# Segmented scans over pairs of rows in a graph network kernel

## The diff under test

Each source gets an even number of rows in the list, so that every pair of rows belongs to one source. The list grows to 412,672 rows, 3,224 per partition, and is filled beforehand: first rows of a pair with key -1, second rows with key -2. For each pair GpSimd computes `second`, the second row plus 0 or, where its key differs from the first row's, minus 3.4e38, and adds the first row to the second; VectorE takes the maximum of the first row and `second`. The 64 scans run over the pairs, at most 100 in a chunk. There are three input buffers in place of two. The load of `x` moves behind the third chunk's load, and the addition to `xs` behind GpSimd's pairs.

```diff
+RCOLS = -(-(E + N) // (2 * P)) * 2
+ROWS = P * RCOLS
+SJ = 200
+SFIRST, SLAST = 120, 104
+FILLN = RCOLS // 26
...
+            V.memset(fill[:, :, 0:A], 0.0)
+            V.memset(fill[:, 0:FILLN - 1:2, A:ROW], -1.0)
+            V.memset(fill[:, 1:FILLN:2, A:ROW], -2.0)
...
             sp.dma_start(comb.rearrange("(c p) k -> p c k", p=TP), comb_s[0:TP, :, :]).then_inc(p_comb, 16)
+            for k in range(26):
+                sp.dma_start(edge_view(by_src, 1)[:, k * FILLN * ROW:(k + 1) * FILLN * ROW],
+                             fill.rearrange("p j f -> p (j f)")).then_inc(s_init, 16)
...
+            link(V.tensor_scalar(local_i[:, :], cnt[:, :], 1.0, None, ALU.add))
+            link(V.tensor_scalar(local_i[:, :], local_i[:, :], 1, None, ALU.logical_shift_right))
+            V.tensor_scalar(evened[:, :], local_i[:, :], 2.0, None, ALU.mult).then_inc(n_cnt, 1)
...
             def scan_load(g, h):
                 at, n = SSTARTS[g], SSIZES[g]
-                if g >= 2:
-                    sp.wait_ge(c_scan, g - 1)
+                if g >= 3:
+                    sp.wait_ge(c_scan, g - 2)
...
             for g in range(SCHUNKS):
-                scan_load(g, g % 2)
-
+                scan_load(g, g % 3)
+                if g == 2:
+                    sp.wait_ge(s_xpad, 1)
+                    sp.dma_start(xs[:, 0:W - 1, :],
...
+            def add_pairs(g, h):
+                n = SSIZES[g] // 2
+                e = scan_in[h].rearrange("p (j f) -> p j f", f=ROW)
+                one, two = e[:, 1:2 * n:2, 0:A], e[:, 2:2 * n + 1:2, 0:A]
+                pool.wait_ge(c_ready, 2 * g + 1)
+                nc.gpsimd.tensor_tensor(second[:, 0:n, :], two, pen[g % 2][:, 0:n].unsqueeze(2).to_broadcast([P, n, A]),
+                                        ALU.add).then_inc(c_pair, 1)
+                pool.wait_ge(c_pair, 2 * g + 1)
+                nc.gpsimd.tensor_tensor(two, two, one, ALU.add).then_inc(c_pair, 1)
+
+            for g in range(SCHUNKS):
+                add_pairs(g, g % 3)
             pool.wait_ge(s_x, 32)
             pool.wait_ge(s_w, WLOAD)
             nc.gpsimd.tensor_tensor(xs[:, :, :], xs[:, :, :], b2_s[:, :].unsqueeze(1).to_broadcast([P, W, D]),
...
+            def pair_up(g, h):
+                n, v = SSIZES[g] // 2, g % 2
+                if g >= 2:
+                    dve.wait_ge(c_scan, g - 1)
+                dve.wait_ge(c_in[h], g // 3 * 32 + 32)
+                e = scan_in[h].rearrange("p (j f) -> p j f", f=ROW)
+                one, two = e[:, 1:2 * n:2, A], e[:, 2:2 * n + 1:2, A]
+                V.tensor_tensor(pen[v][:, 0:n], two, one, ALU.is_equal).then_inc(c_flag, 1)
+                V.tensor_tensor(flag[v][:, 0:n], one, e[:, 0:2 * n - 1:2, A], ALU.is_equal).then_inc(c_flag, 1)
...
+                V.tensor_scalar(pen[v][:, 0:n], pen[v][:, 0:n], -1.0, BIG, ALU.add, ALU.mult).then_inc(c_ready, 1)
...
             def scan(g, h):
...
+                dve.wait_ge(c_pair, 2 * g + 2)
                 e = scan_in[h].rearrange("p (j f) -> p j f", f=ROW)
...
+                one = e[:, 1:2 * n:2, 0:A]
+                V.tensor_tensor(one, one, second[:, 0:n, :], ALU.max).then_inc(c_ready, 1)
                 if g >= 2:
-                    dve.wait_ge(c_out[h], g // 2 * 16)
+                    dve.wait_ge(c_out[v], g // 2 * 16)
+                dve.wait_ge(c_ready, min(2 * g + 3, 2 * SCHUNKS))
                 for f in range(A):
...
+                        op = V.tensor_tensor_scan(scan_out[v][:, 0:n, at], ctl[v][:, 0:n], e[:, first:first + 2 * n - 1:2, f],
                                                   before_it, op0, op1)
                 op.then_inc(c_scan, 1)
 
+            pair_up(0, 0)
             for g in range(SCHUNKS):
-                scan(g, g % 2)
+                if g + 1 < SCHUNKS:
+                    pair_up(g + 1, (g + 1) % 3)
+                scan(g, g % 3)
```

More of the change, by code:

```diff
@@ L43 @@
 KP = SUPER * ST
-SJ = 191
-SFIRST, SLAST = 100, 160
+RCOLS = -(-(E + N) // (2 * P)) * 2
[3 more added lines that the diff above has]
+FILLN = RCOLS // 26
 SSIZES = [SFIRST] + [SJ] * 15 + [SLAST]
@@ L73 @@
 EPS = 1e-5
-assert sum(SSIZES) == COLS
+assert sum(SSIZES) == RCOLS and not any(n % 2 for n in SSIZES) and FILLN * 26 == RCOLS
 assert E % P == 0 and SUPER % 2 and SCHUNKS % 2 and STEPS * SW == W and RT % 2 == 0
@@ L77 @@
 assert LAG % 2 == 0 and P * LAG >= COLS - 1 + SW * P and LATE % 2
-assert MARK / LOW > 2 * (E + 1) / LOW + P
+assert MARK / LOW > 2 * (ROWS + 1) / LOW + P
 assert TP * TC == COLS and TP < P and HZ * 2 == W and BLOCKS % 2
@@ L110, in dram @@
             return nc.dram_tensor(name, shape, F32, kind="Internal").ap()
-        by_src = dram("by_src", (E + 2, ROW))
-        running = dram("running", (E + 1, D))
+        by_src = dram("by_src", (ROWS + 2, ROW))
+        running = dram("running", (ROWS // 2 + 1, D))
         correction = dram("correction", (NPAD, D))
@@ L122, in node_view, with edge_view @@
             return t.rearrange("(w l) f -> l w f", l=P)
-        def edge_view(t, first=0):
-            return t[first:first + E, :].rearrange("(p j) f -> p (j f)", p=P)
+        def edge_view(t, first=0, n=ROWS):
+            return t[first:first + n, :].rearrange("(p j) f -> p (j f)", p=P)
         ps = ctx.enter_context(nc.psum_tensor("ps", [P, 8 * 512], F32))
@@ L206, in build @@
         present = areas(23552, 2, P, P)
+        fill = area(23808, FILLN, ROW)
+        assert 23808 + FILLN * ROW <= 28288
         above = areas(41900, 2, BY_SIGN * 50, BY_SIGN, 100, dt=BF16)
@@ L238, in build @@
         assert at <= 41900
[L241 to L245, removed]
+        INLEN, PJ = (SJ + 1) * ROW, SJ // 2
+        scan_in = areas(0, 3, INLEN, INLEN)
+        at = 3 * INLEN
+        scan_out = areas(at, 2, PJ * D, PJ, D)
+        at += 2 * PJ * D
+        second = area(at, PJ, A)
+        at += PJ * A
+        flag, sign, limit, pen = (areas(at + 2 * k * PJ, 2, PJ, PJ) for k in range(4))
+        assert at + 8 * PJ <= BIGW - W * D
         half = [areas(HZ * P // 2 * 2 * h, 2, HZ * P // 2, HZ, P, dt=BF16) for h in range(2)]
@@ L280, in build @@
         cnt = sb("cnt", [P, W])
+        evened = sb("evened", [P, W])
         total = sb("total", [P, W])
@@ L348, in build @@
             "p_load", "p_comb", "p_kept", "p_hot", "p_mark", "p_flat", "p_turned", "p_row", "p_index"))
-        p_masked, p_counted, p_moved, p_keys, p_degin, p_degsum, p_seen = (sem(n) for n in (
-            "p_masked", "p_counted", "p_moved", "p_keys", "p_degin", "p_degsum", "p_seen"))
+        p_masked, p_counted, p_moved, p_keys, p_degin, p_degsum, seen = (sem(n) for n in (
+            "p_masked", "p_counted", "p_moved", "p_keys", "p_degin", "p_degsum", "seen"))
         p_got = [sem(f"p_got{k}") for k in range(4)]
@@ L353, in build @@
             "b_hot", "b_lot", "b_same", "b_masked", "b_seed", "b_step", "b_state", "b_snap"))
-        b_looked, b_ranked, b_picked, b_pos, b_rows, b_seen = (sem(n) for n in (
-            "b_looked", "b_ranked", "b_picked", "b_pos", "b_rows", "b_seen"))
+        b_looked, b_ranked, b_picked, b_pos, b_rows = (sem(n) for n in (
+            "b_looked", "b_ranked", "b_picked", "b_pos", "b_rows"))
         b_low = [sem(f"b_low{r}") for r in range(RT)]
@@ L361, in build @@
         j_out = [sem(f"j_out{h}") for h in range(2)]
-        c_in = [sem(f"c_in{h}") for h in range(2)]
+        c_in = [sem(f"c_in{h}") for h in range(3)]
+        c_ready, c_pair = sem("c_ready"), sem("c_pair")
         c_out = [sem(f"c_out{h}") for h in range(2)]
@@ L374, in build @@
         r_row = [sem(f"r_row{h}") for h in range(2)]
-        r_half, r_built, r_added, r_run, r_kept, r_seen = (sem(n) for n in (
-            "r_half", "r_built", "r_added", "r_run", "r_kept", "r_seen"))
+        r_half, r_built, r_added, r_run, r_kept = (sem(n) for n in (
+            "r_half", "r_built", "r_added", "r_run", "r_kept"))
         r_put = [sem(f"r_put{h}") for h in range(2)]
@@ L383, in build @@
         B_HALF = [BLOCKS - BLOCKS // 2, BLOCKS // 2]
-        INIT = 16 * (STEPS + 3)
+        INIT = 16 * (STEPS + 3 + 26)
         def slot(k):
@@ L425, in _ @@
             sp.wait_ge(s_keep, 1)
-            sp.dma_start(running[E:E + 1, :], nothing[1][0:1, 0, :]).then_inc(s_init, 16)
+            sp.dma_start(running[ROWS // 2:ROWS // 2 + 1, :], nothing[1][0:1, 0, :]).then_inc(s_init, 16)
             sp.dma_start(by_src[0:1, :], sentinel[0:1, 0:ROW]).then_inc(s_init, 16)
-            sp.dma_start(by_src[E + 1:E + 2, :], sentinel[0:1, 0:ROW]).then_inc(s_init, 16)
+            sp.dma_start(by_src[ROWS + 1:ROWS + 2, :], sentinel[0:1, 0:ROW]).then_inc(s_init, 16)
             with sp.Fori(0, STEPS) as s:
@@ L464, in _ @@
                     sp.wait_ge(b_scat[r][k], 16 * (SUPER if k < members(SUPER - 1, r) else SUPER - 1))
[L465 to L468, removed]
             sp.wait_ge(s_init, INIT)
-            sp.dma_start(edge_key[:, 2:3], by_src[2:E + 2, :].rearrange("(p j) f -> p j f", p=P)[
```

(78 more changed lines are left out.)

## The program it belongs to

```python
row = edge_index[0]
seg_sum = jax.ops.segment_sum(edge_attr, row, num_segments=N)
seg_max = jax.ops.segment_max(edge_attr, row, num_segments=N)
cnt = jax.ops.segment_sum(jnp.ones((edge_attr.shape[0], 1)), row, num_segments=N)
seg_mean = seg_sum / jnp.maximum(cnt, 1.0)
seg_max = jnp.where(cnt > 0, seg_max, 0.0)
h = jnp.concatenate([seg_sum, seg_max, seg_mean, u[batch]], axis=1)
h = relu(h @ W1 + b1) @ W2 + b2
x = layernorm(x + h)
...
# then two graph convolutions over the same edges (sums by dst), and a layernorm
```

## Baseline

| | |
|---|---|
| time, median of 3 | 7601.82 us (7588.05 to 7611.21) |
| profiled execution | 7605.96 us, span 7604.2 us |
| VectorE busy | 4850.4 us (64%) |
| GpSimd busy | 3567.8 us (47%) |
| scans, L1339 | 533.9 us, 1,088 operations |
| `by_src` loads (L477, L479) | 3151.5 KB, 24.7 us from issue to landing |
| `running` stores (L750) | 6112.0 KB, 24.2 us from issue to landing |

### Profiler output for the unedited kernel

One profiled execution on the slowest core, in us unless ns is written; L12 is line 12 of the kernel. 1 busy time (PEld: TensorE's weight loads), 2 busy tenths in 40 slices (PEclk: granted clock), 3 DMA queues, 4 the chain that ended last, 5 costly groups with the idle time before them and its releaser, 6 DMA issues.

```text
span 7604.2 us, 193391 instructions
## 1 busy us (share of the span) xinstructions
PE 5240.1 (69%) x61826; PEld 4479.9 (59%) x61826; DVE 4850.4 (64%) x8324; ACT 3115.0 (41%) x10686; POOL 3567.8 (47%) x3602
## 2 busy tenths in 40 slices
PE   5666666666666666666666620018999988999998
PEld 4555545545555554545555410006999988999998
DVE  8998888888888888888888459986111111112222
ACT  5777767776767776777767410001000000000000
POOL 3567777777777777777777740013110100111101
PEclk7678888888888888888888555556999999999999
DMA  2135555555555555555555336654998888999998
GB/s 83 45 95 156 166 158 156 155 155 158 164 157 155 155 155 165 161 155 155 155 154 171 88 98 273 277 219 165 388 364 331 343 315 312 366 377 362 361 354 325
DMA packets 1169794, 1625.39 MB, mean 214 GB/s; under 512 B 966540, under 2 KB 1064659, under 8 KB 1070230
## 3 DMA queue, kind: packets, MB, share of 16 engines
q1 hardware_dynamic: 1014230, 1038.86, 40.3%
q10 hardware_dynamic: 37872, 497.40, 16.5%
q0 software_dynamic: 116944, 78.84, 4.1%
HBM read 1048.36 MB, written 567.95 MB: 213 GB/s over the span
## 4 chain that ended last, share of the span: by engine, by line
PE 32%; DMA 20%; DVE 15%; issue 14%; POOL 8%; ACT 7%; ACTq 2%; SPq 1%; DVEq 0%; POOLq 0%
PE ps L1018 21%; DVE arena L1339 7%; POOL by_src L584 6%; DMA arena<-in_edge_attr 6%; DMA arena<-counts 5%; DMA arena<-comb 4%; ACT arena L696 3%; DVE arena L1120 3%; PE ps L905 3%; DMA by_src<-arena,rank 3%; DVE arena L1130 3%; ACT arena L675 2%; PE ps L894 2%; DMA summed<-arena,dst_to 1%; PE ps L872 1%
## 5 line engine op out<-in xcount | busy, mean ns | idle before, releaser
L584 POOL DMA_INDIRECT by_src<-arena,rank x3125 | 3010.7, 963 | 1013.8 <-issue 851.3
L1120 DVE TENSOR_TENSOR arena<-ps,arena 128x1568 bf16<-128x1568 bf16 (+3 forms) x2490 | 2467.6, 1040 | 208.0 <-PE ps L905 207.0
L1018 PE MATMUL ps<-arena 128*128 128x192 bf16 x24108 | 2062.3, 248 | 110.7 <-issue 51.5
L1018 PEld LDWEIGHTS ps<-arena 128*128 128x128 bf16 x24108 | 2019.2, 99 | 133.2 <-issue 72.6
L696 ACT CAST arena<-ps 128x392 bf16<-128x392 f32 x3936 | 1845.3, 498 | 12.3 <-issue 2.3
L905 PE MATMUL ps<-arena 128*128 128x98 bf16 x15744 | 1466.3, 230 | 87.2 <-ACT arena L696 46.2
L894 PE MATMUL ps<-arena 128*128 128x98 bf16 x3125 | 733.8, 235 | 1102.8 <-ACT arena L675 1072.6
L615 POOL DMA_INDIRECT summed<-arena,dst_to x246 | 243.3, 989 | 2125.6 <-DVE arena L1505 2093.9
L1498 DVE TENSOR_REDUCE arena<-ps 128x64 f32<-128x192 f32 x246 | 88.0, 358 | 1801.2 <-PE ps L1018 1801.2
L894 PEld LDWEIGHTS ps<-arena 128*128 128x128 bf16 x3125 | 318.8, 102 | 1457.4 <-ACT arena L675 1406.7
L905 PEld LDWEIGHTS ps<-arena 128*128 128x128 bf16 x15744 | 1032.6, 110 | 206.6 <-ACT arena L696 137.5
(11 more groups left out here) (229 smaller groups left out, 5722.7 us busy)
## 6 DMA issues: line engine op xcount, KB each, us to landing
arena<-counts SPq DMA_DIRECT2D x492, 1568.0 KB, 10.6
counts<-arena ACTq DMA_DIRECT2D x246, 1568.0 KB
arena<-comb SPq DMA_DIRECT2D x781, 128.0 KB
running<-arena ACTq DMA_DIRECT2D x15, 6112.0 KB, 24.2
by_src<-arena,rank POOLq DMA_INDIRECT x3125
arena<-in_edge_attr SPq DMA_DIRECT2D x781, 64.0 KB
arena<-by_src SPq DMA_DIRECT2D x15, 3151.5 KB, 24.7
arena<-dst_rows SPq DMA_DIRECT2D x246, 64.0 KB, 9.7
```

What stands on the lines that cost most here:

```text
L584: nc.gpsimd.indirect_dma_start(out=by_src, out_offset=bass.IndirectOffsetOnAxis(ap=rank[r][:, k:k + 1], axis=0), in_=rows[r][:, k, :], in_ ...
L1018: mm = nc.tensor.matmul(ps_out[h], half[h][z][:, k, :], ys[q][:, z * HZ + k, :], start=(z == 0 and k == 0), stop=(z == 1 and k == HZ - 1))
L1120: op = V.tensor_tensor(o[:, z * size:(z + 1) * size], columns[:, :, :].unsqueeze(1).to_broadcast([P, size, m, 2]), key(k).rearrange("p (k ...
```

## Expected

The prediction took VectorE alone to set the scan stage's pace; with GpSimd taking turns, 267 + 80 + 221 = 568 us, about what the stage takes now, so the kernel stays at 7600 us, range 7400 to 7650.

## Measured

The edit hardly moved the run time (+0.47%).

The changed kernel takes 7635.63 us (median of 10 runs, 7627.54 to 7658.8) where the kernel before takes 7601.74 us (10 runs, 7588.05 to 7611.21). The ratio is 1.0047, with a 95% interval of 1.0038 to 1.0056: slower by about 34 us. The profiled execution has a span of 7635.0 us.

What follows compares the result with a forecast made beforehand.

Steps and rivals of the forecast that it cites:

- the halved scans: Scan stage, VectorE: scans over 1,612 positions per partition take 16.1 times 16.59 us, some 267 us, instead of about 533 us.
- two other terms: Scan stage: GpSimd's two additions per chunk, 221 us in all, and VectorE's maximum and flags, 80 us.
- the engines would take turns: Scan stage: GpSimd's additions hold up VectorE's scans, so their times add to 568 us, about what the stage takes now.
- GpSimd's 221 us: Scan stage, GpSimd: two added operations of 3,200 numbers per chunk, 6.8 us each, 221 us in all.
- maximum and flags: Scan stage, VectorE: about 3.5 us for the maximum and 1.5 us of flags per chunk, 80 us over 16.1 chunks.
- the fill: Writing 412,672 rows of 132 bytes (54 MB) beforehand, while DMA engines are busy 14%: 0 to 20 us.
- the 20 us at the head of the stage: Scan stage's head: x load and 8.95 us wait leave, about 20 us, but GpSimd's 13.38 us addition moves to its end.

## Afterwards

### Why the prediction missed

The forecast was no change, 7600 us within 7400 to 7650 us. The measured 7635.63 us lies inside that range, but the change is slower by 0.47% (0.38 to 0.56%), which the forecast gave a chance of only 0.22. The step that failed is the price of the halved scans: put at 267 us, they take 332 us with nothing in their way. That the time still lies in the range is in part luck, since two other terms were too high by 32 us together.

**The main cause of the outcome.** VectorE's scans and GpSimd's additions take turns, so the work that was moved to GpSimd is paid for in full, and halving the positions saved less than that work costs. A chunk of 200 rows takes 37.1 us, where one of 191 rows took 34.1 us: scans of 20.4 us in place of 32.6 us, but 3.5 us for the maximum and 12.1 us of standstill for GpSimd's 12.5 us. The scan stage, from VectorE's last instruction ahead of it to the first one behind it, grew from 589.8 to 616.5 us. With GpSimd's additions left out it took 421.3 us and the kernel 7441.7 us; with them on VectorE the kernel took 7553.6 us, 0.993 of the kernel before.

**Right: that the engines would take turns.** The prediction read this from one comparison of VectorE that had lasted 8.95 us, until GpSimd's addition ended, and carried it over to the scans, which read two tensors too. In the changed kernel one scan lasted 13.531 us beside GpSimd's 13.49 us addition, where the longest before took 0.620 us. The Trainium skill, "SBUF — State Buffer", sections "Who interferes with whom" and "Summary: rules for kernel authors", says that a VectorE instruction with two SBUF inputs contends with a GpSimd instruction that reads SBUF, and that the second one to issue is blocked fully until the first finishes. The scan of 13.531 us agrees; but in one run GpSimd was held for 12.8 us by a row of about 40 scans, not by one instruction.

**Wrong: 267 us for the scans.** The prediction took 16.59 us for 64 scans of 100 positions from the first chunk of before and multiplied by 16.1 chunks. That chunk is the only one of the kernel before whose scans begin from a constant. All others begin from a number read from SBUF, and with GpSimd's additions left out, so with nothing in their way, 64 of them took 20.4 us per chunk: 306.0 + 14.5 + 11.6 = 332 us in all, 65 us more than the term. With every scan begun from a constant the kernel took 7570.2 us (one run), and the stage 59.5 us less than with the change; with the scans reading neighbouring rows, at half the step, the kernel took 7640.2 us (one run), no less. From 0.509 us at 191 positions and 0.319 us at 100, both begun from SBUF, a position takes 0.19 us / 91 = 2.1 ns and a scan 0.11 us besides. Halving the positions leaves that 0.11 us as it was. The first chunk hid it: at 16.59 us for 100 positions and 32.58 us for 191, the time seems to go by the positions alone.

**Near enough: GpSimd's 221 us.** The additions took 203 us, chunks of all sizes together, and held VectorE for 195 us of them (the prediction's own figures give 220 us). The one with a broadcast input was faster than thought, 5.6 us for 3,200 numbers, the other 7.0 us. The Trainium skill, "GPSIMD Engine Reference", section "Elementwise — side-by-side cycle accounting", gives about 2.6 cycles per element to GpSimd and one to VectorE, at 1.2 and 0.96 GHz; by our estimate from these figures that is 2.17 and 1.04 ns. Of these runs the plain addition agrees, with 2.18 ns on GpSimd and 1.09 ns on VectorE, while the one with a broadcast input took less, 1.75 ns on GpSimd. So GpSimd is the slower place for an operation that stops VectorE anyway.

**Right in size: maximum and flags; not priced: the fill.** The 80 us for maximum and flags were 56.4 us and about 18 us (1.06 us per chunk). The fill was put at 0 to 20 us. VectorE waited 8.6 to 9.2 us for gathers in the five profiles with the fill, against 2.8 us before, and the scan stage began 4.4 us later in all; but its start varied by 17 us among the five, so no run shows what the fill costs the kernel.

**Half right: the 20 us at the head of the stage.** They were saved: the first scan begins 11.6 us after the start of VectorE's last instruction ahead of the stage, where it began 32.2 us after it. But GpSimd's addition to `xs`, now at the end, held one scan for 13.5 us. The prediction named both, which leaves about 7 us.

**The sum as it came out.** The prediction's 267, 80 and 221 us and 13.4 us for the addition to `xs` make 581 us, 8 us less than the 589.8 us of the stage before, which with the fill is about no change. The stage took 616.5 us: 332 us of scans, 74 us of maximum and flags, 195 us of standstill for GpSimd's pairs, 13.5 us for `xs`, and 1 to 2 us that no row accounts for. So it came out 35 us above the sum: 65 us for the scans, less 26 us for GpSimd and 6 us for maximum and flags, and those last 1 to 2 us.

Outside the stage the profiles of the two kernels differ little: 4.4 us more ahead of it, 7.2 us less right behind it, mostly because GpSimd no longer waits for the last store, and 6.9 us more behind the first gather of the nodes. The cause of the 6.9 us stays open. That stretch took 2515 to 2521 us in the five profiles with the new list and 2512 us in the only one before, so it may be chance.

### What to carry to other kernels

Before moving an elementwise operation to GpSimd to unload VectorE, look in the trace for one place where both run on operands in SBUF: if an operation of VectorE lasts until GpSimd's ends, expect the move to add GpSimd's time to VectorE's, and leave the operation where it is faster. When many short instructions replace as many long ones, fit two lengths of the same form and keep the fixed part in the sum; an instruction of the first, special iteration is not that form.

### What was not expected of the hardware

A scan on VectorE costs about 2.1 ns per position (0.509 us at 191, 0.319 us at 100), and about 0.06 us more when its start is read from SBUF than when it is a constant (64 scans in 32.48 or 28.76 us). Reading rows 132 in place of 264 bytes apart changed nothing (32.48 us).

Nor is it only operations with two inputs in SBUF that wait for GpSimd. In the changed kernel a multiplication by a constant (L1370, one input) over 60 numbers took 3.36 us, until GpSimd's addition ended; with the additions on VectorE the same operation took 0.18 us:

```profile
4493.11 3.42 POOL L613 TENSOR_TENSOR arena<-arena 128x1920 f32<-128x1920 f32 x1 [17.59 <-DVE arena L1363]
...
4493.22 3.36 DVE L1370 TENSOR_SCALAR arena<-arena 128x60 f32<-128x60 f32 x1
```

The turns are not even. With GpSimd's pair additions left out, its addition to `xs` begins in the midst of a chunk's scans, and the timeline shows it kept out by them:

```profile
4514.62 17.20 DVE L1385 TENSOR_TENSOR_SCAN arena<-arena 128x100 f32<-128x100 f32 x54
4519.07 25.98 POOL L620 TENSOR_TENSOR arena<-arena,b_s 128x6272 f32<-128x6272 f32 x1 [44.91 <-DMA arena<-in_x]
...
4531.86 13.40 DVE L1354 TENSOR_TENSOR arena<-arena 128x100 f32<-128x100 f32 x1
```

It lasted 25.98 us in place of 13.4 us: 12.8 us until the scans ended at 4531.82, about 40 scans away, and then 13.2 us in which VectorE's comparison was held. So VectorE can keep the turn over many instructions that follow closely. GpSimd kept it nearly as well over its two additions, 0.08 us apart: no more than two scans show beside them.
